# 128 shared features moved into the experts' tail products, and two products of the first stage left unsplit

## The diff under test

Of the 352 shared features the first stage keeps 224 (two blocks). The other 128 are dealt out, 16 to each expert: they take the idle columns 48 to 63 and 112 to 127 of the tail product, and rows 112 to 127 of the down product. Three small loads for each expert (`load_shared`) put them over the zeros of `raw`: two for its gate and up columns, one for its down rows. W2 and the shared down product are multiplied unsplit in fp32. The start loads the first chunk in halves and starts h on the first half; the work on the routing indices goes behind the first chunk; the copy of the router's logits goes from VectorE to ScalarE; the order of several steps in a chunk changes.

```diff
-XA, XGA, XC, XUB, XW = 0, P, 2 * P, 2 * P + CW, 3 * P + CW
+XA, XGA, XC, XUB, XW = 0, P, 2 * P, 3 * P, 4 * P
 QB = KH * XW
-QGA, QGC, QUC, QUB = QB, QB + P, QB + P + CW, QB + P + 2 * CW
-QW = 2 * P + 2 * CW
+QGA, QGC, QUC, QUB = QB, QB + P, QB + 2 * P, QB + 3 * P
+QW = 4 * P
...
+NB = 2
+SHE = SB[2][1] // F
+assert KR == TAIL + SHE
 SGW = 3 * 2 * P
+SGB = NB * 2 * P
...
+        W2G = sb("W2_then_G_hi", XW)
+        W2s = W2G[:, :].rearrange("p (k m) -> p k m", k=KH)
+        Gh = W2G[:, :]
...
-            sp.dma_start(y[:, :, 0:CH], xT[:, :, 0:CH]).then_inc(x_in, 16)
             sp.dma_start(W3s, W3).then_inc(q_in, 16)
-            sp.dma_start(raw[:, BW2:BSG], boot[:, BW2:BSG]).then_inc(w2_in, 16)
-            sp.dma_start(raw[:, BSG:BSD], boot[:, BSG:BSD]).then_inc(sg_in, 16)
-            sp.dma_start(SDraw, boot[:, BSD:BOOT]).then_inc(sd_in, 16)
+            for k, landed in enumerate((x0_in, x_in)):
+                sp.dma_start(y[:, k, 0:CH], xT[:, k, 0:CH]).then_inc(landed, 16)
+            sp.dma_start(W2G[:, :], boot[:, BW2:BSG]).then_inc(w2_in, 16)
+            boot_sg = boot[:, BSG:BSD].rearrange("p (k m) -> p k m", k=KH)
+            sp.dma_start(SGraw, boot_sg[:, :, 0:SGB]).then_inc(sg_in, 16)
+            sp.dma_start(SDs, boot[:, BSD:BSD + NB * H].rearrange("p (b m) -> p b m", b=NB)).then_inc(sd_in, 16)
...
+            def load_shared(e):
+
+                e = real(e)
+                sp.wait_ge(raw_in, e * 96 + 16)
+                blocks = boot[:, BSG:BSD].rearrange("p (k b g m) -> p k b g m", k=KH, b=3, g=2)
+                spare = raw[:, 0:KH * XW].rearrange("p (k g m) -> p k g m", k=KH, g=XW // KR)
+                for k in range(KH):
+                    sp.dma_start(spare[:, k, XC // KR:XC // KR + 2, TAIL:KR],
+                                 blocks[:, k, 2, :, bass.ds(e * SHE, SHE)]).then_inc(raw_in, 16)
+                sp.dma_start(raw[CW:P, DN + H:DN + 2 * H], boot[bass.ds(e * SHE, SHE), BSD + 2 * H:BSD + 3 * H]
+                             ).then_inc(raw_in, 16)
 
             def load_rest(e):
...
@@ -260,6 +279,7 @@
 
                 sp.wait_ge(adw_hi, e)
                 sp.wait_ge(adw_lo, e)
+                load_shared(e)
                 load_rest(e)
...
             def h_products(c):
 
-                pe.wait_ge(xc_hi, c + 1)
-                pe.wait_ge(xc_lo, c + 1)
+                pe.wait_ge(xc0_ok, c + 1)
+                pe.wait_ge(xc_ok, c + 1)
+                pe.wait_ge(hf0_ok, c)
                 pe.wait_ge(hf_ok, c)
                 for m in range(KH):
-                    ms = slice(m * P, (m + 1) * P)
-                    parts = [x for k in range(KH) for x in
-                             three(W2s[:, 0, k, ms], W2s[:, 1, k, ms], xcs[:, 0, k, :], xcs[:, 1, k, :])]
-                    product(PS[:, m, :], parts).then_inc(h_mm, 1)
+                    product(PS[:, m, :], [(W2s[:, k, m * P:(m + 1) * P], xc[:, k, :]) for k in range(KH)]
+                            ).then_inc(h_mm, 1)
...
             def shared_down(c, b):
                 n = SB[b][1]
-                pe.wait_ge(s_ahi, c * 3 + b + 1)
-                pe.wait_ge(s_alo, c * 3 + b + 1)
+                pe.wait_ge(s_mul, c * NB + b + 1)
                 if b == 0:
                     pe.wait_ge(sy_add, c)
                 for m in range(KH):
-                    ms = slice(m * P, (m + 1) * P)
-                    mm = product(PS[:, 6 + m, :], three(SDs[0:n, 0, b, ms], SDs[0:n, 1, b, ms],
-                                                        hSs[0:n, b, 0, :], hSs[0:n, b, 1, :]),
-                                 first=b == 0, last=b == 2)
+                    mm = product(PS[:, 6 + m, :], [(SDs[0:n, b, m * P:(m + 1) * P], sS[b][0:n, :])],
+                                 first=b == 0, last=b == NB - 1)
                 mm.then_inc(sy_mm, 1)
...
+                if first:
+                    pe.wait_ge(consts_in, 16 * 2)
+                    pe.wait_ge(boot_lo, NB)
+                    pe.wait_ge(sd_in, 16)
+                else:
                     gather(c - 1)
-                    shared_down(c - 1, 2)
+                    shared_down(c - 1, 1)
                 pe.wait_ge(rl_cp, c + 1)
-                pe.wait_ge(tot_ok, c)
-                pe.wait_ge(z_all, c)
                 for j in range(TT):
                     mm = pe.transpose(PS[:, 3, j * P:(j + 1) * P], RLs[:, j * P:(j + 1) * P], eye)
                 mm.then_inc(tl_mm, 1)
-                shared_up(c, 1)
                 if last:
                     pe.wait_ge(hf_ok, NCH)
                     g_products(0, pA)
                 else:
                     h_products(c + 1)
-                shared_up(c, 2)
+                shared_up(c, 1)
                 shared_down(c, 0)
-                if not first and not last:
-                    groups_to_rows(c - 1)
-                shared_down(c, 1)
-                if last:
+                if not first:
                     groups_to_rows(c - 1)
                 pe.wait_ge(wn_ok, c + 1)
                 pe.wait_ge(lg_ok, c + 1)
                 for j in range(TT // 2):
...
-                product(pC[0:CW, :], from_h(n, XC, CW), last=False)
+                product(pC, from_h(n, XC), last=False)
...
-                r = slice(0, CW)
                 for m in range(KH):
                     dR = DN + H + m * P
-                    parts = three(w(n, 0, dR, P, r), w(n, 1, dR, P, r), Rhi[n.p][r, :], Rlo[n.p][r, :])
+                    parts = three(w(n, 0, dR), w(n, 1, dR), Rhi[n.p], Rlo[n.p])
...
-            def condition_high(c):
-                act.wait_ge(xc0_ok, c + 1)
-                act.wait_ge(xc_ok, c + 1)
-                act.wait_ge(h_mm, c * KH)
-                copy(xcs[:, 0], xc).then_inc(xc_hi, 1)
-
             def h_high(c):
 
                 act.wait_ge(h_hi, c)
                 act.wait_ge(h_lo, c)
-                for m in range(KH):
+                for m, (relu, high) in enumerate(((hf0_ok, h_hi0), (hf_ok, h_hi))):
                     act.wait_ge(h_mm, c * KH + m + 1)
-                    last = act.activation(hf[:, m, :], PS[:, m, :], ACT.Relu, bias=b2s[:, m:m + 1])
-                last.then_inc(hf_ok, 1)
-                act.wait_ge(hf_ok, c + 1)
-                copy(hs[:, 0, :, bass.ds(c * CH, CH)], hf).then_inc(h_hi, 1)
-
-            act.wait_ge(xc0_ok, 1)
-            copy(xcs[:, 0, 0], xc[:, 0]).then_inc(xc_hi0, 1)
-            act.wait_ge(xc_ok, 1)
-            copy(xcs[:, 0, 1], xc[:, 1]).then_inc(xc_hi, 1)
+                    act.activation(hf[:, m, :], PS[:, m, :], ACT.Relu, bias=b2s[:, m:m + 1]).then_inc(relu, 1)
+                    act.wait_ge(relu, c + 1)
+                    copy(hs[:, 0, m, bass.ds(c * CH, CH)], hf[:, m, :]).then_inc(high, 1)
...
+            def shared_silu(c, b, first):
                 n = SB[b][1]
-                act.wait_ge(sg_mm, c * 3 + b + 1)
-                act.wait_ge(s_mul, c * 3 + b)
-                act.activation(sS[0:n, :], PS[0:n, 4, :], ACT.Silu).then_inc(s_sil, 1)
-
-            def shared_high(c, b, first):
-                n = SB[b][1]
-                act.wait_ge(s_mul, c * 3 + b + 1)
+                act.wait_ge(sg_mm, c * NB + b + 1)
                 if not first:
-                    act.wait_ge(sy_mm, c * 3 + b - 2)
-                copy(hSs[0:n, b, 0, :], mS[0:n, :]).then_inc(s_ahi, 1)
+                    act.wait_ge(sy_mm, c * NB + b - 1)
+                act.activation(sS[b][0:n, :], PS[0:n, 4, :], ACT.Silu).then_inc(s_sil, 1)
...
+                copy(lg, PS[:, 3, :].rearrange("p (j s) -> p j s", j=TT)[:, :, 0:E]).then_inc(lg_ok, 1)
...
+            def inverse_onehot():
+                dve.wait_ge(consts_in, 16 * 2)
+                dve.tensor_copy(invf, invs).then_inc(inv_step, 1)
...
             def shared_mul(c, b):
                 n = SB[b][1]
-                dve.wait_ge(s_sil, c * 3 + b + 1)
-                dve.wait_ge(s_ahi, c * 3 + b)
-                dve.wait_ge(s_alo, c * 3 + b)
-                dve.tensor_tensor(mS[0:n, :], PS[0:n, 5, :], sS[0:n, :], ALU.mult).then_inc(s_mul, 1)
+                dve.wait_ge(s_sil, c * NB + b + 1)
+                dve.tensor_tensor(sS[b][0:n, :], PS[0:n, 5, :], sS[b][0:n, :], ALU.mult).then_inc(s_mul, 1)
...
-                    dve.tensor_tensor(mC[TAILS, :], pC[TAILS, :], sC[TAILS, :], ALU.mult).then_inc(mulC[n.p], 1)
+                    dve.tensor_tensor(mC[TAILSH, :], pC[TAILSH, :], sC[TAILSH, :], ALU.mult).then_inc(mulC[n.p], 1)
...
-            def condition_low(c):
-                pool.wait_ge(xc_hi, c + 1)
-                pool.tensor_tensor(xcs[:, 1], xc, f32(xcs[:, 0]), sub).then_inc(xc_lo, 1)
-
             def h_low(c):
-                pool.wait_ge(h_hi, c + 1)
                 cols = bass.ds(c * CH, CH)
-                pool.tensor_tensor(hs[:, 1, :, cols], hf, f32(hs[:, 0, :, cols]), sub).then_inc(h_lo, 1)
+                for m, high in enumerate((h_hi0, h_hi)):
+                    pool.wait_ge(high, c + 1)
```

(195 more changed lines are left out.)

104 lines of the change are left out of this document (27 added, 77 removed).

## The program it belongs to

```python
def _L0_cond_ref(v, q, W3, b3, W2, b2):
    q_emb = jax.nn.relu(q @ W3 + b3)
    n = v.shape[1]
    v_sum = jnp.sum(v, axis=1, keepdims=True)
    x = (n * v + v_sum) * q_emb[:, None, :]
    return jax.nn.relu(x @ W2 + b2)
...
scores = jax.nn.softmax(x @ gate_weight.T, axis=-1)
topk_w, topk_idx = jax.lax.top_k(scores, TOPK)
w_dense = jnp.zeros((T, E), x.dtype).at[jnp.arange(T)[:, None], topk_idx].add(topk_w)
flat = w_dense[:, inv_mapping]
scalar = flat.sum(-1)
soft = jax.nn.softmax(jnp.where(flat == 0, -1000000000.0, flat), axis=-1)

def expert(muW, gW, gqa, gqb, gs, uW, uqa, uqb, us, dW, dqa, dqb, ds, w):
    xe = x + w @ muW.T
    gate = jax.nn.silu(_fused_linear(xe, gW, gqa, gqb, gs, w))
    up = _fused_linear(xe, uW, uqa, uqb, us, w)
    return _fused_linear(gate * up, dW, dqa, dqb, ds, w)
...
y = jnp.einsum('fth,tf->th', outs, scalar).reshape(b, s, h)
sh = jax.nn.silu(hidden_states @ sh_gate_W.T) * (hidden_states @ sh_up_W.T) @ sh_down_W.T
return y + sh
```

## Where the time went without the edit

| | |
|---|---|
| time, median of 3 | 921.71 us |
| the profiled execution: its time, and the span of its trace | 923.62 us, 921.8 us |
| TensorE matmul busy | 879.9 us (95%) |
| VectorE busy | 686.7 us (75%) |
| ScalarE busy | 577.6 us (63%) |
| GpSimd busy | 354.6 us (38%) |
| TensorE, VectorE, GpSimd busy from 60 to 100 us (first stage) | 36.0, 36.3, 27.6 us |
| TensorE, VectorE, GpSimd busy from 500 to 880 us (experts) | 380.0, 283.2, 125.2 us |

### One profiled run, no edit

How to read it: one execution, slowest core, us unless ns; L and a number is a source line. 1 busy time by engine, 2 the same in 40 slices (tenths; PEclk the granted TensorE clock), 3 DMA queues, 4 the chain that set the end, 5 groups by cost and what they waited for, 6 DMA issues and landing times.

```text
span 921.8 us, 15162 instructions
## 1 busy us (share of the span) xinstructions
PE 879.9 (95%) x3748; PEld 689.3 (75%) x3748; DVE 686.7 (75%) x1026; ACT 577.6 (63%) x940; POOL 354.6 (38%) x325
## 2 busy tenths in 40 slices
PE   4989889979999999999999999999999999999996
PEld 3766667657777877777777777777777777777874
DVE  6689987657777777777777777777677777777775
ACT  3566656566666666666666666666666666666663
POOL 4576666343333333333333333332433233322221
PEclk9899999999999999999999999999999999999999
DMA  6300001332333223322332233223322332222224
GB/s 211 117 24 23 23 23 36 122 110 72 76 109 100 78 71 113 96 75 77 113 94 73 70 114 95 70 70 114 95 70 70 114 95 70 70 75 70 72 88 161
DMA packets 39791, 78.77 MB, mean 85 GB/s; under 512 B 4640, under 2 KB 6048, under 8 KB 39776
## 3 DMA queue, kind: packets, MB, share of 16 engines
q1 hardware_dynamic: 39200, 78.43, 28.7%
q10 hardware_dynamic: 576, 0.17, 0.1%
HBM read 70.06 MB, written 8.52 MB: 85 GB/s over the span
## 4 chain that ended last, share of the span: by engine, by line
PE 80%; issue 5%; ACT 4%; POOL 4%; DVE 4%; DMA 1%; SPq 1%; DVEq 0%; POOLq 0%; ACTq 0%
PE ps L326 79%; POOL arena_r L1070 1%; POOL arena_r L1075 1%; ACT arena_r L547 1%; ACT L608 1%; POOL arena_f L1021 1%; ACT arena_f L582 1%; DVE arena_f L756 1%; DVE arena_f L807 1%; DMA packed_scratch<-arena_r 1%; DMA y<-in_xT 1%; ACT arena_f L608 0%; DVE arena_f L896 0%; ACT arena_f L547 0%; POOL arena_r L1025 0%
## 5 line engine op out<-in xcount | busy, mean ns | idle before, releaser
L547 ACT ACTIVATE arena_r<-arena_f 64x512 fp32r<-64x512 f32 (+4 forms) x490 | 302.7, 632 | 24.1 <-DVE arena_f L807 6.7
L326 PE MATMUL ps<-h_split,arena_r 128*128 (+3 forms) x1056 | 275.4, 400 | 2.8 <-DVE h_split L800 2.4
L326 PE MATMUL ps<-arena_r 128*128 128x512 f32 (+3 forms) x880 | 232.0, 402 | 10.6 <-DVE arena_r L783 5.0
L326 PEld LDWEIGHTS ps<-h_split,arena_r 128*128 128x128 f32 (+1 forms) x1056 | 196.9, 188 | 55.3 <-issue 4.4
L326 PEld LDWEIGHTS ps<-arena_r 128*128 128x128 f32 (+3 forms) x880 | 164.9, 190 | 53.4 <-issue 8.5
L326 PE MATMUL ps<-h_split,W_even 128*128 (+3 forms) x768 | 200.6, 396 | 0.5 <-ACT arena_f L547 0.3
L326 PEld LDWEIGHTS ps<-h_split,W_even 128*128 128x128 f32 (+1 forms) x768 | 141.6, 185 | 39.1 <-issue 2.2
L326 PE MATMUL ps<-arena_r,W_even 128*128 128x512 f32 (+4 forms) x640 | 164.6, 394 | 1.3 <-DVE arena_r L937 1.3
L1114 POOL TENSOR_TENSOR arena_f<-arena_f 128x512 f32<-128x512 f32 x64 | 82.8, 1293 | 187.8 <-ACT arena_f L691 187.8
L326 PEld LDWEIGHTS ps<-arena_r,W_even 128*128 128x128 f32 (+4 forms) x640 | 118.5, 185 | 31.1 <-issue 1.7
L547 ACT ACTIVATE arena_f<-ps 64x512 f32<-64x512 f32 (+2 forms) x96 | 55.1, 574 | 133.7 <-PE ps L326 117.8
(11 more groups left out here) (99 smaller groups left out, 900.2 us busy)
## 6 DMA issues: line engine op xcount, KB each, us to landing
arena_f<-soft_scratch SPq DMA_DIRECT2D x128, 256.0 KB, 3.5
arena_r<-packed_scratch SPq DMA_DIRECT2D x192, 48.0 KB
arena_f<-soft_scratch SPq DMA_DIRECT2D x64, 128.0 KB
raw<-in_raw SPq DMA_DIRECT2D x8, 996.0 KB, 5.0
y<-in_xT SPq DMA_DIRECT2D x8, 512.0 KB, 4.0
out_T<-y SPq DMA_DIRECT2D x8, 512.0 KB, 3.8
packed_scratch<-arena_r SPq DMA_DIRECT2D x24, 128.0 KB
scales<-in_scale SPq DMA_DIRECT2D x8, 368.0 KB, 4.0
```

Of the source, the lines that this page charges most:

```text
L326: mm = pe.matmul(out, lhsT, rhs, start=first and n == 0, stop=last and n == len(parts) - 1)
L547: return act.activation(out, in_, ACT.Copy)
```

## Timing with the edit

Run time went down by 2.5%.

The changed kernel takes 899.31 us (median of four, 898.22 to 900.66), the kernel before 922.02 us beside it: a ratio of 0.975 (95% interval 0.9732 to 0.9768), 22.7 us less.

The account below looks back on a forecast made before the run. TensorE and VectorE were taken as nearly full in the first stage (36 of 40 us each), TensorE as full in the expert stage. Sum: 921.7 - 28 - 4 + 2 + 7 + 1.5 = 900 us, range 889 to 911.

Parts of the forecast that it names:

- TensorE's work per chunk: First stage: 42 split matmuls leave TensorE (9.8 us), 8 unsplit fp32 ones come (about 7 us); net about 2.8 us a chunk.
- The wait for VectorE: First-stage chunk: VectorE's 2.35 us multiplication falls well under 1 us without GpSimd's splits; most of TensorE's 1.5 us wait goes.
- the chunk's gain: First stage: less TensorE work and a shorter VectorE wait, taken as 3.5 us a chunk, 28 us over eight.
- The wait for the scales: Expert changes: three narrow loads go ahead, exceeding 0.9 us of margin; TensorE waits near 1.2 us at six experts, 7 us.
- The hand-over between the stages: Between first and expert stage: SyncE waits for the weights before it issues on, losing about 1.5 us.
- The wider tail: Expert stage: the tail product loads 128 columns of weights instead of 112, costing about 0.04 us a unit, 2 us in all.
- The start: Kernel start: first h product begins near 8.5 us instead of 12.10, with longer fp32 matmuls at low pace; 4 us gained.

## Looking back

### Why the prediction was right, and where its terms were not

What it said was that the time falls from 922 to 900 us: 28 us gained in the chunks and 4 at the start, against 7 lost to waits for an expert's scales, 2 to a wider tail product and 1.5 at the hand-over. The time is 899.3 us, but that the sum holds so closely is luck, because errors cancel: by the traces 37 us were gained up to the first expert product, where 32 were forecast, and 14 given back behind it, where 10.5 were.

The main cause of the gain: a chunk of the first stage takes 15.25 us instead of 19.6. In eight chunks that is 35 us, and the traces show 34.4 us less from the first shared product to the first expert product. Less TensorE work is 3.2 of the 4.35 us a chunk (the chunk less its idle time: 17.8 us before, 14.6 after), shorter waits are 1.1 (1.8 to 0.7). Neither part of the change does this alone: leaving the shared block out of the kernel before made a chunk longer (20.8 us), unsplitting W2 and the shared down product made it 18.4, both together 16.8 with the steps of a chunk in their old order; the new order is the last 1.5 us.

**TensorE's work per chunk, 2.8 us net.** Forecast from 42 split matmuls out (each one of three on values split into a rounded part and a rest) and 8 unsplit fp32 ones in; 3.2 us were measured. Right in kind, near in size. In the changed kernel the conditioning product h and the up product behind it take 6.25 us (71.53 to 77.78), which leaves 3.5 us for four fp32 matmuls once twelve split ones are taken off at 0.23 us: 0.87 us each, 3.8 times a split one. The Trainium skill, "FP8 and Floating Point Precision", section "TensorE Precision Notes", counts four passes for true FP32, and the trace agrees, with 3.8.

**The wait for VectorE, "most of 1.5 us".** It fell to 0.7 us, and the reason given was right as far as it went: the VectorE multiplication of 256 columns that TensorE waited for took 2.35 us beside GpSimd's splitting and takes 0.43 us now. In a run with one shared block less and the splits kept, that multiplication began while GpSimd subtracted and ended 0.27 us after GpSimd did. With W2 and the shared down product unsplit and all else as before, VectorE was busy 12.9 us a chunk instead of 17.8, with the same operations. The Trainium skill, "SBUF — State Buffer", section "SBUF: two separate sides", says that a VectorE operation with two SBUF inputs and a GpSimd one that reads SBUF exclude each other for a whole instruction. The traces agree: multiplications with one operand in PSUM kept 0.68 to 0.69 us in every kernel.

Two things were missed. The blocking is not gone: in the changed kernel GpSimd's subtraction for h runs from 76.14 to 78.85 us, and two VectorE operations in that time take 1.21 and 1.37 us (0.41 and 0.43 with unsplitting alone). VectorE runs without a gap from there to the multiplication, for which TensorE still waits 0.69 us; no run took that subtraction away. And with both parts in the old order the wait for the multiplication was gone, but two others, 1.5 us for a ScalarE copy and 0.6 us for GpSimd's subtraction for h, stood in its place. Shorter waits needed the new order too.

**The step that failed: the chunk's gain sized as a sum of separate terms, 3.5 us.** It measured 4.35, and the terms are not separate. With the block of 128 features alone left out of the kernel before, a chunk took 20.8 us instead of 19.6 and the time rose to 934.1: the block's matmuls had filled waits of TensorE, which grew from 1.8 to 5.8 us a chunk, and behind the longest of them TensorE worked 2.8 us at a granted clock of 0.50. At full clock the chunk would have been 19.4 us, an estimate from the times of the same matmuls elsewhere: no gain either. With unsplitting alone a chunk took 18.4 us and the time was 913.0, with TensorE never idle in it. With both in the old order it took 16.8 us. So here taking the block's matmuls away paid only once the splitting of the two products had left GpSimd. The new order, which the prediction gave no price at all, is the rest: 16.8 to 15.25 us, nearly all of it waits (2.1 to 0.7). Which of its steps does it is open.

**The wait for the scales, 7 us.** Right: six waits, 6.0 us together, and the six changes of expert took 8.1 us longer. With the three narrow loads issued some 5 us earlier in the unit and all else equal the kernel took 891.3 us, 8.0 less. The delay came from the order of issue, not from the rows.

**The hand-over between the stages, 1.5 us.** Too small: 4.1. SyncE did stand still from 134.2 to 139.1 us until the weights landed; the unit's first load went out 1.2 us behind the first expert product, where it had gone out 1.0 us ahead of it, and TensorE waited 3.2 us for it instead of 0.7. But over the whole hand-over TensorE's waits grew only from 6.3 to 7.7 us. The larger part of the 4.1 us are matmuls at a lower clock, which the prediction did not have: the granted clock was 0.50 from 164 to 168 us and 0.65 to 172, and 1.00 throughout in the kernel before. Without the narrow loads (their features left out) it took 1.6 us more than before, with waits of 6.4 us and a clock of 0.60 for 4 us. So the loads' own share is 1.3 us of waits; why the clock fell longer in one trace than in another is open.

**The wider tail, 0.04 us in every unit, 2 us.** Wrong in place: 11.13 us a unit in the even experts, as before, and 11.18 in the odd ones, about 1.4 us in all. Without the narrow loads the odd ones kept 11.18, so the loads are not the cause. The two sets of weights lie in different buffers; why only one pays is open.

**The start, 4 us.** 2.7 in the trace. The first h product began at 8.43 us as forecast (8.5), but its fp32 matmuls ran 6.3 us there. In the kernel with the narrow loads issued earlier, which has the same start, the granted clock from 8 to 20 us was 1.00 instead of 0.88, h took 5.1 us, and the first shared product came at 15.4 instead of 17.2 us. In the kernel without the narrow loads, at the same clock of 1.00, h began only at 9.15 us, and the first shared product came at 17.15. So the traces of this start give 2.7 to 4.5 us.

### What to carry to other kernels

Matmuls that filled a wait for another engine were free here, and removing them alone cost 12 us: look first at what TensorE would wait for in the gap, and shorten that. An fp32 matmul, at 1.3 times the three split ones that it replaces (0.87 against 0.69 us), can be worth it when it takes the splitting off GpSimd and so frees VectorE. And a load put ahead of one with 0.9 us of margin was paid as soon as the margin was gone; issued in an idle stretch of the queue it was not, and that alone gave 8 us.

### What the runs showed that was not expected

With less to do, TensorE got slower: with one shared block less it stood idle 1.3 us, worked 1.6 us and stood idle 3.1 us in each chunk, and then six matmuls that take 1.6 us elsewhere took 2.6. The granted clock was 0.50 at their start, the lower of its two levels (1.2 of 2.4 GHz), and 1.00 again 2.8 us later. In the kernel before, behind a wait of 1.5 us, it stayed at 1.00 from 60 to 100 us. And a VectorE operation of 0.43 us was stretched to 2.3 us by one GpSimd operation. In the kernel before its mean over six chunks was 2.35 us, so the chunk's order brought the two together each time.
